# Ternary weights of an attention block, turned in 32 bits by pairs of tiles, and a new order of the first batch

## The diff under test

- A pass of `ternary` takes two tiles and there are two passes, both in 32 bits and in place: scale and add the magic number, then clip to the magic number plus and minus 1. TensorE turns these 32-bit tiles into two banks a pair; ScalarE subtracts the magic number while it copies the pair into `wT` as bf16.
- The rows of batch 0 are turned in front of the weights, and the queries and keys of batch 0 are computed after the first four pairs, before the two pairs of the values. The first load of x holds batch 0 alone, and its rounding stands behind the last sum of weights.
- The row maxima of batch 0 are interleaved with the queries and keys of batch 1, whose values come behind them.
- The projection's two pairs are made ternary behind `scale_qk(1, 1)`, turned in steps p = 2 and 3 of batch 0 and copied there. Their raw tiles have a place of their own (`wproj`), no longer under `qst` and `kst`.
- The rows of ones in `kst` are written by ScalarE at the start, no longer by GpSimd.

```diff
         def turn_bank(i):
-            return i if i < WT // 2 else 4 + i - WT // 2
+            return (0, 2, 0, 2, 4, 6, 6, 6)[i]
+
+        def weight_tiles(i):
+            return wraw[:, 2 * i:2 * i + 2, :] if i < WT // 2 else wproj[:, 2 * i - WT:2 * i - WT + 2, :]
...
             sp.dma_start(wraw[:, 0:WCH, :], wqkv_v[:, 0:WCH, :]).then_inc(s_w[0], 16)
-            sp.dma_start(xs[:, 0:2 * TB, :], x_tok[:, 0:2 * TB, :]).then_inc(s_x[0], 16)
+            sp.dma_start(xs[:, 0:TB, :], x_tok[:, 0:TB, :]).then_inc(s_x[0], 16)
             for i in range(1, WT // WCH):
                 sp.dma_start(wraw[:, i * WCH:(i + 1) * WCH, :], wqkv_v[:, i * WCH:(i + 1) * WCH, :]).then_inc(s_w[i], 16)
-            sp.dma_start(wraw[:, WT:WALL, :], wproj_v).then_inc(s_w[WT // WCH], 16)
-            sp.dma_start(xs[:, 2 * TB:NT, :], x_tok[:, 2 * TB:NT, :]).then_inc(s_x[1], 16)
+            sp.dma_start(wproj[:], wproj_v).then_inc(s_w[WT // WCH], 16)
+            sp.dma_start(xs[:, TB:NT, :], x_tok[:, TB:NT, :]).then_inc(s_x[1], 16)
...
-            nc.gpsimd.memset(kst[0][KS:KS + 1].bitcast(F32), 1.0).then_inc(ones_row, 1)
-            pool.wait_ge(ones_row, 1)
             low_parts(0)
             stack_low(0, 0)
-            pool.wait_ge(s_wT, WALL // 2)
-            nc.gpsimd.memset(kst[1][KS:KS + 1].bitcast(F32), 1.0).then_inc(ones_row, 1)
-            pool.wait_ge(ones_row, 2)
             low_parts(1)
...
             def weights_out(i):
                 act.wait_ge(s_wT_ps, i + 1)
+                k = turn_bank(i)
                 nc.scalar.activation(wT[:, :, 2 * i * P:(2 * i + 2) * P].rearrange("p k (t o) -> p t k o", o=P),
-                                     bankbf(turn_bank(i))[:, 0:2 * KC * P].rearrange("p (t k o) -> p t k o", t=2, k=KC),
-                                     ACT.Copy).then_inc(s_wT, 1)
+                                     psum[:, k:k + 2, :].rearrange("p t (k o) -> p t k o", k=KC),
+                                     ACT.Identity, bias=unshift[:], scale=1.0).then_inc(s_wT, 1)
...
+                    if b == 0 and p in (2, 3):
+                        weights_out(WT // 2 + p - 2)
...
-            for i in range(WT // 2):
+            act.wait_ge(s_const, 8)
+            for e in range(2):
+                nc.scalar.activation(kst[e][KS:KS + 1].rearrange("p h n -> p (h n)"), ones[0:1, 0:1].to_broadcast([1, H * N]),
+                                     ACT.Copy).then_inc(ones_row, 1)
+            act.wait_ge(ones_row, 2)
+            columns_in(0)
+            for i in range(4):
                 weights_out(i)
-            columns_in(0)
             high_in(0)
-            values_in(0, 0)
+            for i in range(4, WT // 2):
+                weights_out(i)
             copy_piece(0, 0, 0)
             copy_piece(0, 0, 1)
+            values_in(0, 0)
             columns_in(1)
             copy_piece(0, 0, 2)
             copy_piece(0, 0, 3)
+            max_columns(0)
             values_in(1, 1)
-            for i in range(WT // 2, WALL // 2):
-                weights_out(i)
-            max_columns(0)
             high_in(1)
             all_batches(batch)
...
             def ternary(i):
-                part = slice(i * WCH, (i + 1) * WCH)
-                w = 0 if i < WT // WCH else 1
-                link(nc.vector.tensor_scalar(wraw[:, part, :], wraw[:, part, :], wscale[:, w:w + 1], MAGIC, ALU.mult, ALU.add))
-                link(nc.vector.tensor_scalar(wraw[:, part, :], wraw[:, part, :], MAGIC, 1.0, ALU.subtract, ALU.min))
-                nc.vector.tensor_scalar(wtern[:, part, :], wraw[:, part, :], -1.0, None, ALU.max).then_inc(s_tern, 1)
+
+                tiles = weight_tiles(i)
+                w = 0 if i < WT // 2 else 1
+                link(nc.vector.tensor_scalar(tiles, tiles, wscale[:, w:w + 1], MAGIC, ALU.mult, ALU.add))
+                nc.vector.tensor_scalar(tiles, tiles, MAGIC + 1.0, MAGIC - 1.0, ALU.min, ALU.max).then_inc(s_tern, 1)
...
             weight_sums(0)
-            quantize(0)
+            row_scale(0)
             weight_sums(1)
             link(weight_sums(2))
+            weight_total(0, slice(0, WT))
+            round_rows(0)
             weight_mean(0, slice(0, WT))
             values_scale(0)
             quantize_out(0)
-            for i in range(WT // WCH):
+            for i in range(WT // 2):
                 ternary(i)
+            scale_qk(0, 0)
             quantize(1)
             dve.wait_ge(xT_ps, 1)
             quantize_out(1)
-            scale_qk(0, 0)
             link(weight_sums(WT // WCH))
+            weight_total(1, slice(WT, WALL))
+            row_max(0, range(0, PAIRS // 2))
             weight_mean(1, slice(WT, WALL))
-            ternary(WT // WCH)
-            row_max(0, range(PAIRS))
+            row_max(0, range(PAIRS // 2, PAIRS))
             scale_qk(1, 1)
+            for i in range(WT // 2, WALL // 2):
+                ternary(i)
...
             def turn_weights(i):
-                pe.wait_ge(s_tern, 2 * i // WCH + 1)
+                pe.wait_ge(s_tern, i + 1)
+                if i in (2, 3):
+                    pe.wait_ge(s_wT, i - 1)
+                if i == 5:
+                    pe.wait_ge(xT_sb, 1)
+                    pe.wait_ge(r_sb, 1)
+                if i == 6:
+                    pe.wait_ge(v_sb, 2 * TB)
+                if i == 7:
+                    pe.wait_ge(s_wT, 7)
                 for t in range(2):
                     for k in range(KC):
-                        at = (t * KC + k) * P
-                        ins = nc.tensor.transpose(bankbf(turn_bank(i))[:, at:at + P], wtern[:, 2 * i + t, k * P:(k + 1) * P], identb[:])
+                        ins = nc.tensor.transpose(psum[:, turn_bank(i) + t, k * P:(k + 1) * P], weight_tiles(i)[:, t, k * P:(k + 1) * P], ident[:])
                 ins.then_inc(s_wT_ps, 1)
...
+            def queries_and_keys(b, tiles):
+                if tiles[0] == 0:
+                    pe.wait_ge(xT_sb, b + 1)
+                    if b == 0:
+                        pe.wait_ge(s_wT, 4)
+                    if b == 1:
+                        pe.wait_ge(real_ready, OG // 2)
+                    if b >= 2:
+                        pe.wait_ge(exp_done, PAIRS * (b - 1))
+                for o in tiles:
                     for k in range(KC):
                         ins = mm(psum[:, o // 2, (o % 2) * N:(o % 2 + 1) * N], wT[:, k, o * P:(o + 1) * P], xqT[:, k, :],
                                  start=(k == 0), stop=(k == KC - 1))
                     if o % 2:
                         ins.then_inc(qk_ps, 1)
...
+            def values_of_rows(b):
                 pe.wait_ge(r_sb, b + 1)
+                if b == 0:
+                    pe.wait_ge(s_wT, WT // 2)
+                if b == 1:
+                    pe.wait_ge(mx_done, H)
...
+                    if h == 0 and b == 1:
+                        pe.wait_ge(s_wT, WALL // 2)
...
+                    if b == 0 and p in (2, 3):
+                        turn_weights(WT // 2 + p - 2)
...
             weight_total(0)
-            for i in range(WT // 2):
+            rows_in(0)
+            for i in range(4):
                 turn_weights(i)
-            qkv(0)
-            qkv(1)
-            weight_total(1)
-            for i in range(WT // 2, WALL // 2):
+            queries_and_keys(0, range(OG))
+            for i in range(4, WT // 2):
                 turn_weights(i)
-            scores_for_max(0, 0, range(PAIRS))
-            pe.wait_ge(s_wT, WALL // 2)
+            values_of_rows(0)
+            rows_in(1)
+            for o in range(OG):
+                queries_and_keys(1, [o])
+                if o == 2:
+                    weight_total(1)
+                max_heads(0, 0, [o])
+            max_heads(0, 0, range(OG, H))
             turn_max(0)
+            values_of_rows(1)
             pe.wait_ge(ones_row, 2)
             all_batches(batch)
             turn_rows(B - 1)
```

More of the change, by code:

```diff
@@ L89, in build @@
         mask_s = sb("mask_s", [P, P], BF16)
+        unshift = sb("unshift", [P, 1])
         xq_t = sb("xq_t", [P, TB, C])
@@ L130, in build @@
         krow = nc.dram_tensor("krow", (HK, KP), F32, kind="Internal").ap()
+        wproj = sb("wproj", [P, WALL - WT, C])
         where[0] = cin_at
@@ L133, in build @@
         wraw_at = where[0]
-        wraw = sb("wraw", [P, WALL, C])
-        wtern = sb("wtern", [P, WALL, C], BF16)
+        wraw = sb("wraw", [P, WT, C])
         where[0] = wraw_at
@@ L257, in stack @@
                 if b == 1:
-                    sp.wait_ge(s_wT, WALL // 2)
+                    sp.wait_ge(s_wT, WT // 2)
                 hif = hi[:].bitcast(F32)
@@ L309, in _ @@
             nc.gpsimd.memset(cx[:], 0.0).then_inc(s_const, 1)
+            nc.gpsimd.memset(unshift[:], -MAGIC)
             nc.gpsimd.memset(mhalf[:], -0.5).then_inc(s_const, 1)
@@ L507, in weight_sums, with weight_total @@
                 dve.wait_ge(s_w[i], 16)
```

(38 more changed lines are left out.)

## The computation

```python
def _act_quant(x):
    s = 127.0 / jnp.clip(jnp.max(jnp.abs(x), axis=-1, keepdims=True), 1e-05)
    return jnp.clip(jnp.round(x * s), -128.0, 127.0) / s
def _weight_quant(w):
    s = 1.0 / jnp.clip(jnp.mean(jnp.abs(w)), 1e-05)
    return jnp.clip(jnp.round(w * s), -1.0, 1.0) / s
def _bitlinear(x, w):
    return jnp.einsum('bnc,oc->bno', _act_quant(x), _weight_quant(w))

qkv = _bitlinear(x, w_qkv).reshape(B, N, 3, H, D)
q, k, v = (qkv[:, :, 0], qkv[:, :, 1], qkv[:, :, 2])
attn = jnp.einsum('bnhd,bmhd->bhnm', q, k) * SCALE
attn = jax.nn.softmax(jnp.where(causal, attn, NEG), axis=-1)
out = jnp.einsum('bhnm,bmhd->bnhd', attn, v).reshape(B, N, C)
return _bitlinear(out, w_proj)
```

## The kernel as it stood

| what | before |
|---|---|
| time, median of 3 runs (lowest, highest) | 1110.16 us (1109.1, 1112.19) |
| time of the profiled execution | 1109.7 us |
| span of that execution's profile | 1107.9 us |
| TensorE (PE) busy | 992.4 us, 90% of the span |
| VectorE (DVE), ScalarE (ACT), GpSimd (POOL) busy | 771.0, 483.1, 311.8 us |
| copy of a turned pair of weight tiles, L392, mean of 8 | 1020 ns |
| row maximum of a head, L568, mean in 0 to 90 us | 556 ns |
| PE busy in the first six of 40 slices, in tenths | 1 6 8 9 9 9 |
| granted PE clock in the same slices, in tenths | 9 9 5 9 9 9 |

### One profiled run, no edit

The page is one execution under the profiler, slowest core; times in us unless marked ns, Lnnn a source line. Parts: engine busy times, 40 slices in busy tenths (PEclk is TensorE's granted clock), DMA queues, the critical chain, the costliest instruction groups (busy, mean ns, idle before and its releaser), DMA issues.

```text
span 1107.9 us, 19853 instructions
## 1 busy us (share of the span) xinstructions
PE 992.4 (90%) x7042; PEld 865.9 (78%) x7058; DVE 771.0 (70%) x1517; ACT 483.1 (44%) x775; POOL 311.8 (28%) x469
## 2 busy tenths in 40 slices
PE   1689999999867999996689999999999999999995
PEld 1467777767646777775578989999999999999994
DVE  7667788777745899998984425666666666665766
ACT  1536566766433000001552224666655566653322
POOL 2442123233212777775420550000000000004332
PEclk9959999999888999998899999999999999999997
DMA  8323335443301444434100654677777777654433
GB/s 305 88 66 67 72 96 135 122 102 97 84 1 47 130 126 137 137 123 140 58 1 1 222 199 144 217 243 240 236 243 242 242 235 236 198 189 140 135 114 114
DMA packets 82363, 158.60 MB, mean 143 GB/s; under 512 B 7576, under 2 KB 35352, under 8 KB 82304
## 3 DMA queue, kind: packets, MB, share of 16 engines
q1 hardware_dynamic: 74880, 134.73, 39.3%
q0 software_dynamic: 7424, 23.08, 6.9%
HBM read 99.89 MB, written 36.78 MB: 123 GB/s over the span
## 4 chain that ended last, share of the span: by engine, by line
PE 39%; DVE 8%; POOL 3%; issue 2%; ACT 1%; DMA 1%; POOLq 0%; ACTq 0%
PE psum L1946 24%; PE psum L1961 12%; POOL xg L1453 3%; PE psum L1876 2%; DVE hl L1725 1%; DVE stats L1623 1%; DVE xs L1617 1%; DVE xl L1714 1%; PE psum L1868 1%; DVE n L1635 0%; DVE hr L1723 0%; ACT hh L1526 0%; DVE got L1752 0%; ACT xh L1495 0%; DMA xrow<-xg 0%
## 5 line engine op out<-in xcount | busy, mean ns | idle before, releaser
L1136 PE MATMUL psum<-kv,toep 128*128 128x288 f32 x640 | 155.4, 406 | 0.8 <-ACT cT L1034 0.8
L1136 PEld LDWEIGHTS psum<-kv,toep 128*128 128x128 f32 x640 | 121.5, 190 | 34.5 <-ACT cT L1034 1.0
L1462 POOL DMA_INDIRECT got<-yg,slot_i x32 | 31.8, 995 | 393.8 <-DMA yg<-yout 350.4
L1946 PE MATMUL psum<-xh,wh_g 128*128 128x256 f32 (+1 forms) x468 | 135.1, 289 | 0.8 <-issue 0.8
L1946 PE MATMUL psum<-xl,wh_g 128*128 128x256 f32 (+1 forms) x468 | 132.0, 282 | 0.0
L1946 PE MATMUL psum<-xl,wh_u 128*128 128x256 f32 (+1 forms) x468 | 131.9, 282 | 0.0
L1946 PE MATMUL psum<-xh,wl_g 128*128 128x256 f32 (+1 forms) x468 | 131.6, 281 | 0.0
L1946 PE MATMUL psum<-xh,wh_u 128*128 128x256 f32 (+1 forms) x468 | 131.5, 281 | 0.0
L1946 PE MATMUL psum<-xh,wl_u 128*128 128x256 f32 (+1 forms) x468 | 131.5, 281 | 0.0
L1526 ACT ACTIVATE hh<-hr 128x256 fp32r<-128x256 f32 (+1 forms) x117 | 49.0, 419 | 171.6 <-DVE hr L1723 171.6
L1725 DVE TENSOR_TENSOR hl<-hr,hh 128x256 fp32r<-128x256 f32 (+1 forms) x117 | 57.8, 494 | 58.4 <-ACT hh L1526 58.4
(11 more groups left out here) (250 smaller groups left out, 2423.6 us busy)
## 6 DMA issues: line engine op xcount, KB each, us to landing
stg_g<-in_wg SPq DMA_DIRECT2D x23, 704.0 KB, 4.5
stg_u<-in_wu SPq DMA_DIRECT2D x23, 704.0 KB, 4.4
xg<-zero SPq DMA_DIRECT2D x32, 368.0 KB, 3.9
stg_d<-in_wd SPq DMA_DIRECT2D x23, 512.0 KB, 4.0
xrow<-xg SPq DMA_DIRECT2D x23, 512.0 KB, 5.2
yg<-yout SPq DMA_DIRECT2D x23, 512.0 KB, 4.9
toep<-krow SPq DMA_DIRECT2D x32, 256.0 KB, 3.5
qst<-hi SPq DMA_DIRECT2D x48, 128.0 KB, 2.5
```

Of the source, the lines that this page charges most:

```text
L1136: ins = mm(psum[:, 4 * e + lb, :].rearrange("p (b n) -> p b n", n=YROW)[:, :, 0:PAIRN], toep[e][:, d], kv[e][:, mb * B:(mb + 1) * B, :], s ...
L1462: nc.gpsimd.indirect_dma_start(out=got[i % 2][:, t, w, :], out_offset=None, in_=yg_rows, in_offset=bass.IndirectOffsetOnAxis(slot_i[:, w, ...
L1946: ins = mm(psum[0:w, f, i * J:(i + 1) * J], ww[j.wp][i][:, k, f0:f0 + w], xx[j.xe][:, k, :], start=(k == 0 and ww is wh and xx is xh), sto ...
```

## Measured

Change in run time: -1.3%.

The changed kernel took 1097.49 us (median of 4 runs, 1094.0 to 1100.09) against 1111.18 us of before (4 runs beside it, 1109.1 to 1114.84): 13.7 us less, a ratio of 0.9871 with a 95% interval of 0.9832 to 0.991. Its profiled execution took 1098.01 us, with a span of 1096.2 us.

What follows compares the result with a forecast made beforehand. The prediction took TensorE to wait in a serial start for VectorE's ternary passes, then the stacked queries and keys. Maxima ending about 12 us earlier, less 3 for batch 0, gave about 9 us: 1101 us, 8 times in 10 between 1093 and 1106.

Steps and rivals of the forecast that it cites:

- The direction and the range: Whole kernel: 1101 us, 8 times in 10 between 1093 and 1106; faster by over 0.3% given chance 0.88.
- Queries and keys were to start at 26 to 29 us: Serial start, batch 0: after only four weight pairs they start 8.5 to 11.5 us earlier than 37.55 us.
- GpSimd's fill of ones: Ternary work at the start: a VectorE pass takes 4.50 us beside it, not about 1.25; ScalarE's fill removes 3.3 us.
- The maxima were to start at 41 to 46 us: Batch 0's row maxima, at 58.5 us before, wait instead for stacked parts, value pairs and ScalarE's copies.
- The interleaved maxima: Batch 0's maxima among batch 1's queries and keys: 13 to 18 us for 12.9, ending at 55 to 63.
- Batch 0 was to lose 2 to 4 us: Batch 0's loop: two 1.0 us copies, 16 32-bit transposes and batch 1's later high parts cost 2 to 4 us together.
- VectorE's late passes: Projection weights' ternary passes, moved later: cost little, as VectorE idles 6.5 us there.
- Two passes for three and the shorter first load: VectorE's ternary work in the serial start: these save some 5 us more, besides the fill's 3.3 us.
- The way to the other side: PE at half clock, interleaved pass 20 us, half a batch waiting: 1113 us; slower by over 0.3% given chance 0.04.

## Afterwards

### Why the prediction was right, and what it mis-sized

The direction and the range held: 1101 us was forecast, between 1093 and 1106, and 1097.49 was measured, 13.7 us below before where about 9 was forecast.

The main cause of the gain: batch 0's row maxima start 18.0 us earlier (40.49 us for 58.53), and batch 0 gives 4.2 us of that back. They start with the later of two things, batch 0's stacked queries and keys and the projection's turned weights; the change brings the first forward and moves the second behind the maxima. With the new start alone (fills of ones on ScalarE, short first load, two 32-bit passes by pairs, queries and keys behind four pairs) the kernel took 1102.91 us, and the maxima waited for the projection's weights, to 50.51 us. With the new order alone (maxima interleaved with batch 1, the projection's weights turned in batch 0) it took 1109.73 us, no measurable gain, and the maxima waited for the stacked parts, to 53.78 us. Both together bring 13.7 us where the two alone bring 7 and nothing.

The prediction's steps, one by one:

- Queries and keys were to start at 26 to 29 us; they start at 27.05. That GpSimd's fill of ones made one of VectorE's passes take 4.50 us instead of about 1.25 was read rightly: with nothing but that fill moved to ScalarE, the kernel before fell to 1107.07 us and the pass to 1.23 us.
- The maxima were to start at 41 to 46 us, on the stacked parts and ScalarE's copies. They start at 40.49, when a stacked part lands, just ahead of that range.
- The interleaved maxima were to take 13 to 18 us instead of 12.9 and end 8 to 16 us earlier than before. This is the term that was mis-sized. Counted as the prediction counted, from the first matmul to the turn behind the last, they take 12.4 us, from 40.49 to 52.92, and end 18.5 us earlier: no longer than before, although batch 1's queries and keys are in between. The prediction took the interleaving as a cost and named a TensorE at half clock as the danger, but did not price a faster one. In the kernel before that place ran at a granted clock of 0.51 (60 to 80 us). The changed kernel has TensorE busy for 7.25 of the 8 us from 40 to 48 us, at a granted clock of 1.00; a matmul of a head takes 0.36 us for 0.56 before, and only the last two of the 16 heads are back at 0.56.
- Against the middles of its ranges the start of the maxima came 3.0 us earlier, the pass was 3.1 us shorter, and batch 0 gave back 1.2 us more. The total stayed within its range because that range was wide; the gain in the maxima left its own.
- Batch 0 was to lose 2 to 4 us; it loses 4.2 (31.75 us between ScalarE's copies of the maxima of batch 0 and of batch 1, for 27.52). Its third, fourth and fifth exponential stand 3.88 and 3.68 us apart where they stood 2.16 and 2.68, since the turns (1.04 us) and copies (1.11 us) of the projection's pairs fall between them: 2.7 us. The first exponential comes 2.9 us behind the first scores for 1.5, behind the values and high parts of batch 1 on ScalarE: 1.4 us. VectorE's late passes were to cost little, and cost nothing that shows; it still idles 7.28 us there.
- Two passes for three and the shorter first load were to save some 5 us, as VectorE's time. For the passes that reason was wrong, though its sign was right. With three passes and the bf16 turn put back the queries and keys started only 1.3 us later, at 28.30 us, but the changed kernel took 1104.92 us, 7.4 more. With 22 useless transposes in TensorE's gaps, and the three passes still there, it took 1098.19. What the 32-bit turn by pairs gives is a TensorE with shorter gaps ahead of the queries and keys: 3.65 us for their 32 matmuls, and 6.32 with the longer gaps.
- Of the 10.5 us by which the queries and keys start earlier, differences between runs give an estimate: 3.4 us for the moved fill, 1.0 to 1.3 for the pass that went, 1.8 for four pairs instead of six (with all six awaited they started at 28.83 us and the kernel took 1100.96). The other 4 us, of the shorter load, the later rounding and the rows turned first, were not taken apart.

The way to the other side that the prediction named, a TensorE that stays at half its clock, was a real danger: it is what the changed kernel pays with three passes put back, and it took part of the gain of the new order alone, where TensorE idled 6.41 us ahead of the maxima and its granted clock fell to 0.50.

Left open: whether the interleaving and the place of the projection's weights, which were only tried together, would each do alone; and why the end of the first stage comes 13.1 us earlier and the median time is 13.7 us lower, a difference that the spread of the runs (1094.0 to 1100.09) covers.

### What to carry to other kernels

Where a stage starts with the later of two waits, a change that shortens one is worth only the distance to the other: list all that the stage waits for, with the time at which each is done, before pricing any of them. In a serial start, look at what TensorE does just ahead of a dense stretch; a conversion that looks dearer for it (32-bit turns by pairs) can pay by leaving shorter gaps, and a few fillers show whether that is so: here they took the time from 1104.92 to 1098.19 us. A write of GpSimd that stretches a VectorE pass, here from 1.23 to 4.50 us, belongs where VectorE is idle, or on another engine.

### What the runs showed of the hardware that was not expected

- 32 matmuls of 256 columns took 3.65 or 6.32 us, depending on the idle gaps that TensorE had ahead of them (0.42 and 1.30 us, or 1.73, 1.83 and 1.27), while the granted clock in the profile read 1.00 for both. In these first 35 us the durations (273 and 421 ns) told more than that column.
- A fill of one partition by GpSimd (1 x 4096, 4.55 us) held up a VectorE pass over 128 partitions for 3.3 us: the pass took 4.50 us with it and 1.23 without. A second such fill, later, took GpSimd 3.51 us, and ScalarE takes 3.6 (two in 7.12).
- In a stretch at the faster of the two levels 16 transposes of 128 x 128 in 32 bits took 1.91 us, and 16 in bf16 1.07 us (1.89 us behind gaps of TensorE of 1.73 and 1.83 us).
